# Rows gathered per slot by token numbers from a product of one-hot factors, rotations spread over the slots, routing apart from the latents

## What was changed

- The normalised rows are stored to DRAM in token order by ScalarE's queue. The token of every slot is found as a product of two one-hot factors (place in the tile, and slot tile times row and token tile), summed over the 16 token tiles on TensorE. GpSimd then gathers the rows of each slot tile by these numbers into six buffers. The zeroed buffer, the scatters and the loads back are gone.
- The normalising of the latents follows the routing instead of being mixed with it.
- Of the eight pieces of rotation (queries or keys, four chunks) two are started ahead of the slots and the others at given slots, with their products; the products of the values go to slots 11 to 14. The DMAs that place the parts are all issued by the SyncE queue, at given slots.
- Three weight copies are ahead of the slots instead of two.
- In attention, a batch is normalised one unit later.

```diff
--- before.py
+++ after.py
...
 AHEAD = 5
+XBUFS = 6
...
-        xs = [sb(f"xs{i}", [P, 2, D]) for i in range(3)]
+        xs = [sb(f"xs{i}", [P, D]) for i in range(XBUFS)]
...
-        hidT = [xnT[:, i * F:(i + 1) * F] for i in range(2)]
-        y_sb = [xnT[:, 2 * F + i * 2 * D:2 * F + (i + 1) * 2 * D].rearrange("p (k d) -> p k d", k=2) for i in range(3)]
+        xn_flat = xn[:, :, :].rearrange("p j d -> p (j d)")
+        hidT = [xn_flat[:, i * F:(i + 1) * F] for i in range(2)]
+        y_sb = [xn_flat[:, 2 * F + i * 2 * D:2 * F + (i + 1) * 2 * D].rearrange("p (k d) -> p k d", k=2) for i in range(3)]
...
-        xs_dram = nc.dram_tensor("xs_dram", [SLOT_TILES * P, D], F32, kind="Internal").ap()
+        xn_dram = nc.dram_tensor("xn_dram", [TILES * P, D], F32, kind="Internal").ap()
...
-        p_v = [w_bank[0], w_bank[1], w_bank[2], bank[4][:, :]]
+        p_token = w_bank[2][:, 2 * P:2 * P + 2 * SLOT_TILES]
+        p_v = bank[3]
...
-        p_y = bank[3]
+        p_y = bank[4]
...
-        p_mb = bank[4][:, :].bitcast(BF16)
+        p_mb = [bank[3][:, :].bitcast(BF16)] * 2 + [bank[4][:, :].bitcast(BF16)] * (PAIRS - 2)
...
-            sp.wait_ge(s_init, 9)
-            sl = xs_dram.rearrange("(n p) d -> p n d", p=P)
-            for n in range(0, SLOT_TILES, 4):
-                k = min(4, SLOT_TILES - n)
-                sp.dma_start(sl[:, n:n + k, :], zeros[:, 0:k * D].rearrange("p (k d) -> p k d", d=D)).then_inc(s_zero, 16)
...
-            for n, ready in enumerate((first_part, second_part, third_part)):
-                for q in (1, 0):
-                    place_part(sp, q, 0, n, ready)
...
-                if odd and t + 5 < SLOT_TILES:
-                    sp.wait_ge(xsT_done, t + 1)
-                    load_slots(i + 3)
+                for q in range(2):
+                    for half, start in enumerate((6 - 2 * q, 13 - 2 * q)):
+                        if t == start:
+                            place_part(sp, q, half, 0, first_part)
+                        if t == start + 1:
+                            place_part(sp, q, half, 1, second_part)
+                            place_part(sp, q, half, 2, third_part)
...
-            pool.wait_ge(s_slot, 1)
-            pool.wait_ge(s_xn, TILES - TILES // 4)
-            pool.wait_ge(s_xna, TILES // 4)
-            pool.wait_ge(s_zero, 16 * ((SLOT_TILES + 3) // 4))
-            for j in range(TILES):
-                pool.indirect_dma_start(out=xs_dram, out_offset=bass.IndirectOffsetOnAxis(slot[:, j:j + 1], 0),
-                                        in_=xn[:, j, :], in_offset=None).then_inc(s_scat, 16)
-            pool.wait_ge(s_scat, 16 * TILES)
-            for i in range(3):
-                pool.dma_start(xs[i][:, :, :], slot_rows(xs_dram, i, 2)).then_inc(xs_first[i], 16)
...
             pool.memset(v_all_pads[:, :], 0.0).then_inc(s_pad, 1)
             pool.wait_ge(s_pad, 1)
             for g in range(GROUPS):
                 pool.memset(pad_columns(g, 2 * HD), 1.0).then_inc(s_pad, 1)
+            pool.wait_ge(s_stored, 32)
+            pool.wait_ge(s_token, 1)
+            for t in range(SLOT_TILES):
+                if t >= XBUFS:
+                    pool.wait_ge(xsT_done, t - XBUFS + 1)
+                pool.indirect_dma_start(out=xs[t % XBUFS][:, :], out_offset=None, in_=xn_dram,
+                                        in_offset=bass.IndirectOffsetOnAxis(token[:, t:t + 1], 0)).then_inc(xs_loaded[t % XBUFS], 16)
...
-            for n, ready in enumerate((first_part, second_part, third_part)):
-                for q in (1, 0):
-                    place_part(pool, q, 1, n, ready)
...
+            def store_rows(h):
+                act.wait_ge(s_xn, 3 * TILES // 8 * (h + 1))
+                act.wait_ge(s_xna, TILES // 8 * (h + 1))
+                j = slice(h * TILES // 2, (h + 1) * TILES // 2)
+                act.dma_start(xn_dram.rearrange("(j p) d -> p j d", p=P)[:, j, :], xn[:, j, :]).then_inc(s_stored, 16)
...
+            store_rows(0)
...
+            store_rows(1)
...
-            act.wait_ge(s_latT, 1)
-            nc.scalar.activation(latT[:, :], p_latT[:, :], ACT.Copy).then_inc(s_latTc, 1)
-            for chunk in range(CHUNKS - 1):
-                first_parts(1, chunk)
-                if chunk == 0:
-                    act.wait_ge(v_done, CHUNKS)
-                    for c in range(CHUNKS):
-                        nc.scalar.activation(v_all[:, 4 * c:4 * c + 4, :].rearrange("p j d -> p (j d)"), p_v[c],
-                                             ACT.Copy).then_inc(s_vc, 1)
-                second_parts(1, chunk)
-                first_parts(0, chunk)
-                second_parts(0, chunk)
...
             gelu_tile(0)
+            act.wait_ge(s_latT, 1)
+            nc.scalar.activation(latT[:, :], p_latT[:, :], ACT.Copy).then_inc(s_latTc, 1)
             for t in range(SLOT_TILES):
                 if t + 2 < SLOT_TILES:
                     copy_xT(t + 2)
                 if t + 1 < SLOT_TILES:
                     gelu_tile(t + 1)
-                if t in (0, 1):
-                    first_parts(1 - t, CHUNKS - 1)
-                if t == 2:
-                    second_parts(1, CHUNKS - 1)
-                    second_parts(0, CHUNKS - 1)
+                for q, chunk, start in PIECES:
+                    if t == start + 2:
+                        second_parts(q, chunk)
+                for q, chunk, start in PIECES:
+                    if t == start + 1:
+                        first_parts(q, chunk)
+                if 0 <= t - 12 < CHUNKS:
+                    c = t - 12
+                    act.wait_ge(v_done, c + 1)
+                    nc.scalar.activation(v_all[:, 4 * c:4 * c + 4, :].rearrange("p j d -> p (j d)"), p_v[:, :],
+                                         ACT.Copy).then_inc(s_vc, 1)
...
-            step(v.tensor_reduce(st[:, 4, :], lat, AX.X, ALU.add))
-            v.tensor_scalar(st[:, 0, :], st[:, 4, :], 1.0 / L, None, ALU.mult).then_inc(s_latsum, 1)
...
-            step(v.tensor_tensor(lshift[:, :].rearrange("p (j e) -> p j e", e=E), e3(0), bc(st[:, 5, :], E), ALU.subtract))
...
-            dve.wait_ge(s_latsq, 1)
-            step(v.tensor_reduce(st[:, 4, :], lat_sq, AX.X, ALU.add))
-            step(v.tensor_scalar(st[:, 0, :], st[:, 4, :], 1.0 / L, None, ALU.mult))
-            ask_root(st[:, 0, :], s_latvar, 6, slice(0, TILES))
-            polish_root(s_latroot, 1, 6, slice(0, TILES))
-            dve.wait_ge(s_latg, 1)
-            step(v.tensor_tensor(lat_g, lat_g, bc(st[:, 11, :], L), ALU.mult))
-            v.tensor_tensor(l3, lat_g.rearrange("p (c j) l -> p c j l", c=CHUNKS),
-                            beta.unsqueeze(1).unsqueeze(1).to_broadcast([P, CHUNKS, 4, L]), ALU.add).then_inc(s_latn, 1)
+            step(v.tensor_reduce(st[:, 4, :], lat, AX.X, ALU.add))
+            v.tensor_scalar(st[:, 0, :], st[:, 4, :], 1.0 / L, None, ALU.mult).then_inc(s_latsum, 1)
...
-            v.tensor_copy(slot[:, :], slot_f[:, :]).then_inc(s_slot, 1)
+            edges = probs_all[:, 4 * P:4 * P + TILES * (SLOT_TILES - 1)].rearrange("p (j t) -> p j t", t=SLOT_TILES - 1)
+            step(v.tensor_tensor(edges, bc(slot_f[:, :], SLOT_TILES - 1),
+                                 tile_edge[:, 0:SLOT_TILES - 1].unsqueeze(1).to_broadcast([P, TILES, SLOT_TILES - 1]), ALU.is_ge))
+            step(v.tensor_reduce(digits[:, 0, :], edges, AX.X, ALU.add))
+            step(v.scalar_tensor_tensor(digits[:, 1, :], digits[:, 0, :], float(-P), slot_f[:, :], ALU.mult, ALU.add))
+            step(v.tensor_tensor(slot_is, bc(digits[:, 0, :], SLOT_TILES),
+                                 tile_no[:, :].unsqueeze(1).to_broadcast([P, TILES, SLOT_TILES]), ALU.is_equal))
+            v.tensor_scalar(slot_hot[:, :, 0, :], slot_is, row_no[:, 0:1], None, ALU.mult).then_inc(s_factors, 1)
+            v.tensor_tensor(slot_hot[:, :, 1, :], slot_is, bc(mult128[:, :], SLOT_TILES), ALU.mult).then_inc(s_factors, 1)
+            for j in range(TILES):
+                v.tensor_scalar(place_hot[:, j * P:(j + 1) * P], place_no[:, :], digits[:, 1, j:j + 1], None,
+                                ALU.is_equal).then_inc(s_places, 1)
             step(v.tensor_tensor(nte[:, 1, :], nte[:, 2, :], nte[:, 0, :], ALU.add))
             x3 = cmp[:, :].rearrange("p (t e) -> p t e", e=E)
             step(v.tensor_tensor(x3, bc(tile_no[:, :], E), nte[:, 1, :].unsqueeze(1).to_broadcast([P, SLOT_TILES, E]), ALU.is_ge))
             step(v.tensor_reduce(expert_f[:, :], x3, AX.X, ALU.add))
             v.tensor_scalar(expert[:, :], expert_f[:, :], float(E - 1), None, ALU.min).then_inc(s_expert, 1)
+            dve.wait_ge(token_done, 1)
+            step(v.tensor_copy(token_f[:, :], p_token[:, 0:SLOT_TILES]))
+            v.tensor_tensor(token[:, :], token_f[:, :], p_token[:, SLOT_TILES:2 * SLOT_TILES], ALU.add).then_inc(s_token, 1)
+            dve.wait_ge(s_latsq, 1)
+            step(v.tensor_reduce(st[:, 4, :], lat_sq, AX.X, ALU.add))
```

(165 more changed lines are left out.)

## What the kernel has to compute

```python
def attn(x, W_q, W_dkv, W_uk, W_uv, W_o, ln_gamma, ln_beta):     # x: (8, 256, 128)
    q = heads(x @ W_q)                                            # 16 heads of 8
    lat = layernorm(x @ W_dkv) * ln_gamma + ln_beta               # 32 latents
    k, v = heads(lat @ W_uk), heads(lat @ W_uv)
    q, k = apply_rope(q), apply_rope(k)
    scores = where(causal, q @ k.T / sqrt(8), -inf)
    return merge(softmax(scores) @ v) @ W_o

def ffn(x, W1, b1, W2, b2, Wr, br):                               # W1: (8, 128, 512), W2: (8, 512, 128)
    logits = x @ Wr + br
    e, gate = argmax(logits), max(softmax(logits))
    return (gelu(x @ W1[e] + b1[e]) @ W2[e] + b2[e]) * gate       # each token by its own expert

xn = layernorm(x)
out = x + attn(xn, ...) + ffn(xn, ...)
```

## Baseline

| | before |
|---|---|
| median of 3 runs | 238.2 us (235.33 to 238.41) |
| profiled execution, its time | 235.15 us |
| profiled execution, its span | 233.4 us |
| TensorE matmul busy | 185.2 us, 79% |
| VectorE busy | 145.5 us, 62% |
| ScalarE busy | 112.7 us, 48% |
| GpSimd busy | 108.9 us, 47% |
| bytes moved | 23.31 MB |
| granted TensorE clock, mean | 0.944 |

### Profiler output for the unedited kernel

One profiled execution on the slowest core, in us unless ns is written; L12 is line 12 of the kernel. 1 busy time (PEld: TensorE's weight loads), 2 busy tenths in 40 slices (PEclk: granted clock), 3 DMA queues, 4 the chain that ended last, 5 costly groups with the idle time before them and its releaser, 6 DMA issues.

```text
span 233.4 us, 4951 instructions
## 1 busy us (share of the span) xinstructions
PE 185.2 (79%) x1744; PEld 116.0 (50%) x1744; DVE 145.5 (62%) x335; ACT 112.7 (48%) x227; POOL 108.9 (47%) x192
## 2 busy tenths in 40 slices
PE   0399469939298899888888899989796989987852
PEld 0287134313097789776776344435353535443532
DVE  2953886977627524545465777878686868770254
ACT  2330315234067656444545568665657383858340
POOL 6000337771609950000000576686757567678750
PEclk9999999985579999999999999999999999998598
DMA  6997931156657994111010520101102011111111
GB/s 191 315 233 188 348 146 45 49 130 195 191 182 183 248 240 109 45 48 34 22 27 25 152 68 20 32 25 26 52 18 61 6 41 38 42 39 40 52 44 45
DMA packets 23472, 23.31 MB, mean 100 GB/s; under 512 B 4724, under 2 KB 17396, under 8 KB 23444
## 3 DMA queue, kind: packets, MB, share of 16 engines
q1 hardware_dynamic: 19304, 16.82, 25.0%
q0 software_dynamic: 3088, 5.65, 9.7%
q10 hardware_dynamic: 1056, 0.52, 0.8%
HBM read 11.21 MB, written 5.23 MB: 70 GB/s over the span
## 4 chain that ended last, share of the span: by engine, by line
PE 34%; DVE 19%; DMA 17%; POOL 11%; ACT 7%; issue 6%; SPq 4%; DVEq 1%; POOLq 0%
PE bank L1097 10%; PE wide L1087 9%; DMA rot<-inv_dram 7%; POOL xs_dram L443 7%; DVE mx L778 5%; SPq L367 4%; POOL probs_all L464 4%; DMA inv_dram<-inv 3%; PE bank L903 3%; ACT probs_all L623 3%; PE bank L1053 3%; ACT xnT L571 2%; PE bank L961 2%; DMA xs_dram<-xn,slot 2%; DMA xs<-xs_dram 2%
## 5 line engine op out<-in xcount | busy, mean ns | idle before, releaser
L464 POOL TENSOR_SCALAR_AFFINE_SELECT probs_all<-probs_all 128x512 f32<-128x512 f32 x64 | 40.0, 650 | 71.5 <-ACT probs_all L623 71.0
L623 ACT ACTIVATE probs_all<-wide 128x1536 f32<-128x1536 f32 x32 | 46.4, 1450 | 37.4 <-PE wide L993 37.2
L778 DVE TENSOR_REDUCE mx<-bank 128x2 f32<-128x512 f32 x64 | 41.1, 684 | 7.8 <-PE bank L972 7.6
L571 ACT ACTIVATE xnT<-wide,w 128x128 f32<-128x128 f32 x92 | 26.2, 368 | 16.1 <-PE wide L1087 16.1
L1053 PE MATMUL bank<-probs_all,v_all_pads 128*32 128x128 f32 (+1 forms) x512 | 28.8, 344 | 5.5 <-POOL probs_all L464 5.3
L961 PE MATMUL bank<-causal_neg,ident_b 128*128 128x256 bf16 (+1 forms) x96 | 24.7, 312 | 7.4 <-DVE mx L778 5.9
L1097 PE MATMUL bank<-w,xnT 128*128 x184 | 25.8, 283 | 4.6 <-ACT xnT L571 3.1
L1087 PE MATMUL wide<-xsT,w 128*128 128x128 f32 x184 | 26.1, 287 | 1.3 <-DVE w L804 1.3
L1097 PEld LDWEIGHTS bank<-w,xnT 128*128 128x128 f32 x184 | 22.3, 191 | 7.4 <-issue 7.4
L1087 PEld LDWEIGHTS wide<-xsT,w 128*128 128x128 f32 x184 | 23.9, 203 | 1.9 <-DVE w L804 1.8
L798 DVE TENSOR_TENSOR xnT<-bank,w 128x128 f32<-128x128 f32 x23 | 6.7, 291 | 25.1 <-PE bank L1097 25.1
(11 more groups left out here) (139 smaller groups left out, 278.0 us busy)
## 6 DMA issues: line engine op xcount, KB each, us to landing
stk<-part_early SPq DMA_DIRECT2D x24, 128.0 KB
stk<-probs_all POOLq DMA_DIRECT2D x24, 128.0 KB, 4.9
w_all<-in_W1b SPq DMA_DIRECT2D x2, 1288.0 KB, 8.7
ys_dram<-xnT SPq DMA_DIRECT2D x11, 128.0 KB, 1.9
xs_dram<-probs_all SPq DMA_DIRECT2D x5, 256.0 KB, 7.1
xs<-xs_dram SPq DMA_DIRECT2D x8, 128.0 KB, 4.2
out_rows<-low SPq DMA_DIRECT2D x8, 128.0 KB, 1.9
rot<-inv_dram SPq DMA_DIRECT2D x28, 32.0 KB
```

The lines of the kernel that those rows point to most:

```text
L464: pool.affine_select(out=rows, in_=rows, compare_op=ALU.is_ge, fill=0.0, base=0, pattern=[[0, G], [1, P]], channel_multiplier=-1).then_inc ...
L571: ins = nc.scalar.activation(hidT[t % 2][:, c * P:(c + 1) * P], p_pre[t % 2][:, c * P:(c + 1) * P], ACT.Gelu, bias=w1[t % 3][:, F + c:F + ...
L623: nc.scalar.activation(probs[s % 2], p_st[:, :], ACT.Exp, scale=float(HD) ** -0.5).then_inc(exp_done, 1)
L778: v.tensor_reduce(mx[:, pp, 1, c, uu, :], bk.rearrange("p (a n) -> p a n", n=S), AX.X, ALU.max).then_inc(sm_read, 1)
```

## Forecast, written ahead of the run

It took VectorE to bound slots 0 to 11; 45 + 43 + 35 + 3.6 = 126.6 us to the slots' end gained 1 to 3 us, later normalising 5 to 6, together 7 to 8: 230.5 us, range 221 to 238.

## Timing with the edit

New time over old: 1.055, so slower.

| | before | after |
|---|---|---|
| median, 4 runs each | 237.08 us (235.33 to 238.41) | 253.37 us (248.87 to 257.49) |
| ratio, 95% interval | | 1.055 (1.038 to 1.072) |
| profiled execution, its time and span | 235.15 us, 233.4 us | 248.87 us, 246.8 us |

The change makes the kernel 5.5% slower. The two profiled spans differ by 13.4 us, and the chain of waits of both tells where, if the spans are cut at the same four places: the first transpose of slot rows, the first piece of other work in slot 11 (the first attention unit's scores before, the first products of the values after), the first piece of attention behind the slots, and the end.

What follows compares the result with a forecast made beforehand.

Steps and rivals of the forecast that it cites:

- Its sum up to the end of the slots: Start to end of slots: 45 + 43 + 35 + 3.6 = 126.6 us, 1 to 3 us gained.
- The early start: Before the slots: gathering rows replaces scatters and load back, so the slot loop turns from about 45 us, some 19 earlier.
- Slots 0 to 11 in 43 us: Rotations and weight copies and bias additions need 39 us of VectorE, waits for ScalarE may make 43; 29.5 us before.
- TensorE's products hidden behind it: In the slots: TensorE's 16 added products, 14 us, hide behind VectorE except the values, 3.6 us.
- The later slots at their old 35 us, plus 3.6 us for the products of the values: Slots after the first 12: 35 us as before (92.9 to 127.9), plus 3.6 us of unhidden value products on TensorE.
- Attention 5 to 6 us shorter by normalising a unit later: Attention: normalising later hides VectorE's 7.7 us wait for inverses; TensorE's own work keeps some, 5 to 6 us gained.
- The rival that was named: First 12 slots each wait in turn for ScalarE and VectorE, over 4.5 us: 243 us; slower by over 2%, chance 0.10.

## Looking back

### Why the prediction was wrong

The forecast was 230.5 us, faster; measured were 253.37 us against 237.08, slower by 5.5%. Its sum up to the end of the slots, 126.6 us against 127.9 before, gives a gain of 1.3 us, where it wrote 1 to 3. Its steps, one by one:

- **The early start.** It put the token numbers at 37 us, the first rows at 40 and the turning of the slot loop at 45. Measured: the first gather at 36.1, the first row transpose at 40.3, the first half of slot 1 at 46.5 us. Right within 1.5 us.
- **Slots 0 to 11 in 43 us, because the rotations move into them and VectorE needs 39 us there, with TensorE's products hidden behind it.** From the first half of slot 1 to slot 11 it took 43.8 us, so the size was right, but by luck: VectorE was busy only 29.7 us (a weight copy took 0.52 us instead of 0.7, for one). The kernel before took 26.3 us for these slots. TensorE's busy time rose from 24.1 to 36.5 us, 11.5 us of it the added products of queries and keys, and its idle time from 2.2 to 7.3 us, 6.8 of it waits for VectorE's copies of the weights. With VectorE's and ScalarE's rotation passes cut to 32 of 512 columns for three of four chunks the stretch still took 41.0 us; with TensorE's products cut as well, 33.0. With the weight copies put right behind the bias addition instead of behind the rotation work, and ScalarE's copies of the values one place up in its queue, it took 38.4. So the products were not hidden behind VectorE; they are the larger part, and the order on VectorE comes next.
- **The later slots at their old 35 us, plus 3.6 us for the products of the values.** This is the step that failed. They took 54.8 us, 16.2 us more than the 38.6 forecast, and three slots hold most of that: slots 12 to 14 took 25.9 us between first halves that lay 9.8 us apart before, 16.0 us more, of which the forecast had 2.7 (three of the four chunks of values). The forecast priced the values as TensorE time and never asked when their bank comes free. TensorE makes a chunk of values ahead of the second half of its own slot, in one bank; for the next chunk it must wait for ScalarE's copy; and the copy stands in ScalarE's queue behind the gelu of the slot whose first half TensorE has only just made. So first half, gelu, copy, values, scores and second half follow each other in every one of these slots. In these slots TensorE waited three times 1.7 us for the copy. With the copies alone moved one place up, ahead of that gelu, the waits were gone and the three slots took 14.7 us. TensorE's idling also takes its clock down (0.69 to 0.73 there), but that is the smaller part: with TensorE kept at 1.00 by idle products and the order as it was, they took 21.8 us.
- **Attention 5 to 6 us shorter by normalising a unit later.** Alone on the kernel before, this brought 5.7 us (232.73 against 238.44 us, ratio 0.978, 0.971 to 0.986), 5.5 us of them in the trace of attention, and VectorE's wait of 7.7 us for the inverses between 130 and 210 us was gone. In the changed kernel that wait is down to 1.0 us, and the trace shows 3.8 us. The mechanism was right and the size nearly so; why the changed kernel keeps 1.7 us less was not settled.
- **The rival that was named, over 4.5 us for each of the first 12 slots because each waits in turn for ScalarE and VectorE,** gave the right side for the wrong slots: those took 4.0 us each, and slots 12 to 14 some 8.6.

The main cause of the measured slowdown is the place of ScalarE's copies of the values, behind gelu. The first rows stood ready 23.1 us earlier, and from there to slot 11 the kernel gave back 20.5 us, 2 more than forecast. Slots 12 to 14 then took 16.0 us more than before; without these the span would have been 2.6 us shorter than before instead of 13.4 longer. Moving the copies alone took 11.2 us off those slots and 10.4 off the kernel, 239.6 us in the mean against 238.3 of the kernel before: the slowdown was all but gone. Of the 16.0 us, 4.8 stay, and 3.5 of them are the values' own products. With both orders put right, the value copies and the weight copies, the kernel takes 234.95 us, 0.986 of the kernel before (0.977 to 0.994). That is still 2.2 us more than the kernel before with the later normalising alone: the rest of the change, even then, brings nothing of its own.

The Trainium skill's page "TensorE: Matmul & The Clock Gate", section "Architectural detail: the array is 16× 32×32, not 1× 128×128", says that ScalarE and VectorE work their queues strictly in order. By that rule a copy cannot pass a gelu that waits, and the trace agrees: in slot 12 the gelu runs from 95.71 us, the copy of values follows it at 96.85 and ends at 97.35, 1.7 us after TensorE went idle for it. The skill's page "Perfetto Trace Analysis", section "Matmuls", advises that independent groups of products go through different PSUM banks, so that one is read while the next is made. The four chunks of values share one bank, so that rule bears on them; but with the single bank kept and only the copies moved, TensorE no longer waited for them at all. Here the place in the queue was enough; a second bank with the old order, which might have freed TensorE as well, was not tried.

### What to carry to other kernels

When work moves from a stretch that waits into a pipelined loop, price it by the handovers it adds and not by its busy time alone: for each new product ask which engine empties its bank, and what stands ahead of that in the engine's queue. A copy that frees a resource belongs ahead of the next long operation that depends on the same producer; here one place in a queue was worth 11 us in three slots. Work that is called hidden behind another engine needs the busy time of both: here the products said to be hidden took 11.5 us of TensorE, which was busy 36.5 of 43.8 us. Split a change into its parts before judging it: one line of this one, normalising later, was worth 5.7 us by itself, and the rest hid it.

### What the runs showed of the hardware

The same stretch ran at either level of TensorE's clock from one execution to the next. From 30 to 36 us TensorE was busy 2.57 of 6.00 us, at a granted clock of 1.00 in the changed kernel, and of 0.50 in the kernel whose copies of the values stand one place earlier in ScalarE's queue. In this stretch the two programs do the same. First the changed kernel, then the other (us, busy times of the engines, granted clock, DMA share, GB/s):

```profile
30.00:36.00 6.00, 2.57 (x16) 1.67 (x16) 5.79 (x27) 0.00 (x0) 0.00 (x0) 1.00 0.00 0
```

```profile
30.00:36.00 6.00, 2.57 (x16) 1.65 (x16) 5.79 (x27) 0.00 (x0) 0.00 (x0) 0.50 0.00 0
```

The first products of the keys that follow took 1.98 us in the first and 3.78 in the second. What decides between the two in a given execution was not tested; it is why a stage had to be read here with its clock beside it.
